# Quantised feed-forward in a stack of eight layers: convolution taps as diagonal matmuls, one batch's second half beside the next batch's first

**Trace summary.** One profiled execution on the slowest core, in us unless ns is written; L12 is line 12 of the kernel. 1 busy time (PEld: TensorE's weight loads), 2 busy tenths in 40 slices (PEclk: granted clock), 3 DMA queues, 4 the chain that ended last, 5 costly groups with the idle time before them and its releaser, 6 DMA issues. The chain is left out here.

```text
span 4871.0 us, 66698 instructions
## 1 busy us (share of the span) xinstructions
PE 3348.9 (69%) x17607; PEld 1668.2 (34%) x17733; DVE 2907.6 (60%) x7895; ACT 1703.0 (35%) x2353; POOL 1222.8 (25%) x1257
## 2 busy tenths in 40 slices
PE   3999995222347777776976777777228999962598
PEld 1343432111112222223653444444113434332365
DVE  2665665888648888895224555555736666635711
ACT  0454553222114433443214555455104545530011
POOL 3443320111254443410103222221023121100032
PEclk7999997555668888898997888888559999985599
DMA  4635420000154343511027888887033425211043
GB/s 114 115 76 95 84 53 18 0 0 0 43 115 100 79 91 82 100 30 41 0 37 205 229 224 229 227 236 229 26 63 68 64 52 81 40 57 39 18 101 72
DMA packets 198783, 430.23 MB, mean 88 GB/s; under 512 B 25392, under 2 KB 77456, under 8 KB 193696
## 3 DMA queue, kind: packets, MB, share of 16 engines
q1 hardware_dynamic: 192288, 417.74, 37.1%
q0 software_dynamic: 6144, 8.39, 1.0%
HBM read 265.38 MB, written 134.22 MB: 82 GB/s over the span
## 5 line engine op out<-in xcount | busy, mean ns | idle before, releaser
L420 DVE CUSTOM_DVE_ANT_0 A_sums<-A_p_ps,A_bias 128x512 bf16<-128x512 f32 x1536 | 1006.5, 687 | 559.4 <-PE A_p_ps L267 537.1
L493 ACT ACTIVATE A_probs<-A_p_ps 128x1024 f32<-128x1024 f32 x512 | 523.4, 1024 | 543.9 <-PE A_p_ps L285 542.4
L267 PE MATMUL A_p_ps<-A_k_stack,A_q_stack 96*128 96x512 bf16 x1536 | 535.2, 398 | 206.0 <-DVE A_nmax L420 190.9
L281 PE MATMUL A_p_ps<-A_q_stack,A_k_stack 99*128 99x512 bf16 x1536 | 473.1, 390 | 3.4 <-DMA A_q_stack<-A_m_row 2.2
L295 PE MATMUL A_oT_ps<-A_probs,A_v_aug 128*17 128x512 f32 x3072 | 428.9, 632 | 6.4 <-ACT A_probs L493 4.3
L493 ACT ACTIVATE A_probs<-A_probs 128x1024 f32<-128x1024 f32 x256 | 270.6, 1057 | 429.5 <-DVE A_probs L435 429.0
L1070 DVE CUSTOM_DVE_ANT_0 A_scores<-A_qk_ps,A_rel_in 128x384 f32<-128x384 f32 (+3 forms) x512 | 233.1, 487 | 214.8 <-PE A_qk_ps L955 126.5
L267 PEld LDWEIGHTS A_p_ps<-A_k_stack,A_q_stack 96*128 96x128 bf16 x1536 | 139.1, 99 | 625.6 <-DVE A_nmax L420 527.2
L978 PE MATMUL A_t_ps<-ident,A_scores 128*128 128x128 f32 x1280 | 226.8, 317 | 140.6 <-DVE A_probsT L1060 130.3
L435 DVE TENSOR_TENSOR A_probs<-A_p_ps,A_biasT 128x1024 f32<-128x1024 f32 x256 | 311.7, 1219 | 2.6 <-PE A_p_ps L281 2.5
L285 PE MATMUL A_p_ps<-A_biasT,ident_bf 128*128 128x512 bf16 x906 | 280.9, 380 | 7.0 <-issue 0.4
(11 more groups left out here) (343 smaller groups left out, 5591.8 us busy)
## 6 DMA issues: line engine op xcount, KB each, us to landing
A_parts_dram<-A_parts SPq DMA_DIRECT2D x48, 768.0 KB, 4.2
A_k_stack<-A_parts_dram SPq DMA_DIRECT2D x144, 256.0 KB, 9.9
A_q_stack<-A_parts_dram SPq DMA_DIRECT2D x144, 256.0 KB, 9.6
A_rel_dram<-A_rel_out SPq DMA_DIRECT2D x64, 512.0 KB, 4.5
A_rel_in<-A_rel_dram SPq DMA_DIRECT2D x64, 512.0 KB
A_rel_dram<-A_rel_out SPq DMA_DIRECT2D x64, 384.0 KB, 3.4
A_rel_in<-A_rel_dram SPq DMA_DIRECT2D x64, 384.0 KB, 4.3
A_ctxT<-in_ctxT SPq DMA_DIRECT2D x32, 512.0 KB, 11.8
```

Source lines behind the costliest of these rows:

```text
L267: nc.tensor.matmul(p1_ps[i % 2][:, :], q_stack[0:KS, a_par, j * GH + i, t * P:(t + 1) * P], k_stack[0:KS, a_par, j * GH + i, :], start=Tru ...
L281: last = nc.tensor.matmul(p2_ps[half][:, i % 2, :], k_stack[:, par, j * GH + i, kb * P:(kb + 1) * P], q_stack[:, par, j * GH + i, :], star ...
L420: nc.vector.tensor_tensor_reduce(out=sums[:, i % NX, :], in0=p1_ps[i % 2][:, :], in1=bias[:, (par + over) % NB, t, :], scale=-1.0, scalar= ...
L493: nc.scalar.activation(dst, src, ACT.Exp).then_inc(exp_done, 1)
```

**Timings so far.**

| what | before |
|---|---|
| median of three runs, us | 4882.21 |
| the profiled execution, us | 4872.73 |
| its span in the profile, us | 4871.0 |
| busy over the span: TensorE, VectorE, ScalarE, GpSimd | 69%, 60%, 35%, 25% |
| granted TensorE clock, mean of the span | 0.828 |

**Task.**

```python
def _L0_ffn_ref(x, w1, conv_w, conv_b, w2):
    ...
        def act_quant(x):
            scale = 127.0 / jnp.clip(jnp.max(jnp.abs(x), axis=-1, keepdims=True), 1e-05)
            return jnp.clip(jnp.round(x * scale), -128, 127) / scale

        def weight_quant(w):
            scale = 1.0 / jnp.clip(jnp.mean(jnp.abs(w)), 1e-05)
            return jnp.clip(jnp.round(w * scale), -1, 1) / scale

        def bit_linear(x, w):
            xq = x + jax.lax.stop_gradient(act_quant(x) - x)
            wq = w + jax.lax.stop_gradient(weight_quant(w) - w)
            return jnp.einsum('bsd,hd->bsh', xq, wq)

        def depthwise_conv1d(x_bcl, w, b):
            y = jax.lax.conv_general_dilated(x_bcl, w, window_strides=(1,), padding=[(1, 1)], dimension_numbers=('NCH', 'OIH', 'NCH'), feature_group_count=x_bcl.shape[1])
            return y + b[None, :, None]
        h = bit_linear(x, w1)
        h = depthwise_conv1d(h.transpose(0, 2, 1), conv_w, conv_b)
        h = h.transpose(0, 2, 1)
        h = jax.nn.silu(h)
        return bit_linear(h, w2)
...
x = x + _L0_ffn_ref(_layernorm(x, axis=-1), L0_ffn_w1, L0_ffn_conv_w, L0_ffn_conv_b, L0_ffn_w2)
```

**Modification.** The convolution becomes three f32 matmuls for each unit, with 128x128 diagonal matrices of the taps that ScalarE builds once, added up in PSUM; SiLU reads them there and adds the bias. ScalarE also makes the magnitudes, so that VectorE folds in one pass. The multiplication by the scales moves from GpSimd to VectorE. The work is laid out in frames of eight slots: in a slot TensorE projects one unit, convolves the unit before and contracts a rounded unit of the previous batch; VectorE multiplies, rounds, scales and folds one unit each, and the row work of the next batch is spread over the slots. The second product is gathered unit by unit in a tile that holds all four row blocks. Preparing the first batch's rows stands ahead of the weights, and the second weights are quantised in the first slot. Cut to its core:

```diff
+    LAG = 3
+    RING = 4
...
-                for c in range(HC):
-                    nc.gpsimd.tensor_tensor(act_out[:, c, :], act_out[:, c, :], sc_bc[:, :], ALU.mult).then_inc(u_done, 1)
...
-                        nc.vector.scalar_tensor_tensor(cv[:, k % 2, :], hs[:, k % 2, 0:S], taps[:, k, 0:1], cv[:, k % 2, :],
-                                                       op0=ALU.mult, op1=ALU.add).then_inc(tap0, 1)
...
-                        nc.vector.scalar_tensor_tensor(cv[:, k % 2, :], hs[:, k % 2, 2:S + 2], taps[:, k, 2:3], cv[:, k % 2, :],
-                                                       op0=ALU.mult, op1=ALU.add).then_inc(tap2, 1)
...
-                        nc.vector.scalar_tensor_tensor(peak[:, :], act_out[:, k, :], -1.0, peak[:, :] if k else act_out[:, 0, :],
-                                                       op0=ALU.mult, op1=ALU.max).then_inc(peak_step, 1)
...
-                        nc.scalar.activation(cv[:, c % 2, :], hs[:, c % 2, 1:S + 1], ACT.Identity, bias=conv_bias[:, c:c + 1],
-                                             scale=taps[:, c, 1:2]).then_inc(tap1, 1)
...
+        tap_diag = sb("tap_diag", [P, HC, 3, P], F32)
+        act_out = sb("act_out", [P, 2, HC, S], F32)
+        sizes, peak = sb("sizes", [P, 2, S], F32), sb("peak", [P, 2, S], F32)
+        hq = sb("hq", [P, RING, S], BF16)
+        y_ps = pb("y_ps", [P, TPB, D], F32)
...
+        def quantised(b, par, c, lag):
+            return (b - 1, 1 - par, c - lag) if c >= lag else (b - 2, par, c - lag + HC)
...
+        def frames(engine, frame):
+            frame(-1, 1, range(HC))
+            frame(0, 0, range(HC))
+            frame(1, 1, range(HC))
+            with engine.Fori(0, (B - 4) // 2) as twice:
+                for k in range(2):
+                    frame(twice * 2 + 2 + k, k, range(HC))
+            frame(B - 2, 0, range(HC))
+            frame(B - 1, 1, range(HC))
+            frame(B, 0, range(HC))
+            frame(B + 1, 1, range(LAG + 2))
...
+            def project(b, par, c):
+                if c == 0:
+                    pe.wait_ge(xqT_ready, b + 1)
+                if not isinstance(b, int) or unit(b, c) >= 2:
+                    pe.wait_ge(h_scaled, unit(b, c) - 1).then_inc(apart_pe, 1)
+                if isinstance(b, int) and unit(b, c) == 0:
+                    pe.wait_ge(w_ready, 1)
+                for k in range(DC):
+                    last = nc.tensor.matmul(h_ps[c % 2][:, :], w1_q[:, k, c * P:(c + 1) * P], xqT[:, par, k, :],
+                                            start=k == 0, stop=k == DC - 1)
+                last.then_inc(h_done, 1)
+            def convolve(b, c):
+                if isinstance(b, int) and unit(b, c) == 0:
+                    pe.wait_ge(tap_diags, 1)
+                pe.wait_ge(h_scaled, unit(b, c) + 1).then_inc(apart_pe, 1)
+                if not isinstance(b, int) or unit(b, c) >= 2:
+                    pe.wait_ge(silu_done, unit(b, c) - 1)
+                for k in range(3):
+                    last = nc.tensor.matmul(cv_ps[c % 2][:, :], tap_diag[:, c, k, :], hs[:, c % 2, k:k + S],
+                                            start=k == 0, stop=k == 2)
+                last.then_inc(conv_done, 1)
...
+            def contract(b, c):
+                if c == 0 and (not isinstance(b, int) or b >= 1):
+                    pe.wait_ge(y_read, b * TPB)
+                pe.wait_ge(hq_ready, unit(b, c) + 1).then_inc(apart_pe, 1)
                 for t in range(TPB):
+                    last = nc.tensor.matmul(y_ps[:, t, :], hq[:, c % RING, t * P:(t + 1) * P], w2_q[:, c, :],
+                                            start=c == 0 and t % 2 == 0, stop=c == HC - 1 and t % 2 == 1)
+                last.then_inc(y_done, 1)
+            def frame(b, par, slots):
+                for c in slots:
+                    after = (b, par, c + 1) if c < HC - 1 else (b + 1, 1 - par, 0)
+                    if exists(after[0]) and c < HC - 1:
+                        project(*after)
+                    if exists(b):
+                        convolve(b, c)
+                    if c == 1 and exists(b - 1):
+                        peaks(b - 1, 1 - par)
+                    if c == 2 and exists(b - 1):
+                        scales(b - 1)
+                    if c == 6 and exists(b + 1):
+                        rows_in(b + 1)
+                    if c == HC - 1 and exists(after[0]):
+                        project(*after)
+                    bq, _, cq = quantised(b, par, c, LAG + 1)
+                    if exists(bq):
+                        contract(bq, cq)
+            frames(pe, frame)
...
+            def scale(b, par, c):
+                if c == 0:
+                    dve.wait_ge(inv_ready, b + 1)
+                dve.wait_ge(h_done, unit(b, c) + 1).then_inc(apart_dve, 1)
+                if not isinstance(b, int) or unit(b, c) >= 2:
+                    dve.wait_ge(conv_done, unit(b, c) - 1)
+                nc.vector.tensor_tensor(hs[:, c % 2, 1:S + 1], h_ps[c % 2][:, :], inv_bc[:, par, :], ALU.mult).then_inc(h_scaled, 1)
+            def fold(b, par, c):
+                dve.wait_ge(size_done, unit(b, c) + 1).then_inc(apart_dve, 1)
+                if c:
+                    dve.wait_ge(folded, unit(b, c))
+                nc.vector.tensor_tensor(peak[:, par, :], sizes[:, c % 2, :],
+                                        peak[:, par, :] if c else sizes[:, 0, :], ALU.max).then_inc(folded, 1)
...
+            def quantise(b, par, c):
+                if c == 0:
+                    dve.wait_ge(sc_ready, b + 1)
+                nc.vector.tensor_tensor(act_out[:, par, c, :], act_out[:, par, c, :], sc_bc[:, par, :], ALU.mult).then_inc(u_done, 1)
+            def round_unit(b, par, c):
+                dve.wait_ge(u_done, unit(b, c) + 1).then_inc(apart_dve, 1)
+                if not isinstance(b, int) or unit(b, c) >= RING:
+                    dve.wait_ge(y_done, unit(b, c) - RING + 1)
+                nc.vector.tensor_scalar(hq[:, c % RING, :], act_out[:, par, c, :], MAGIC, -MAGIC, ALU.add, ALU.add).then_inc(hq_ready, 1)
+            def out_rows(b, par):
+                dve.wait_ge(y_done, (b + 1) * HC)
+                dve.wait_ge(sc2_ready, (b + 1) * 2)
                 for t in range(TPB):
                     tile = x_sb[:, bass.ds(b * TPB + t, 1), :]
+                    nc.vector.scalar_tensor_tensor(tile, y_ps[:, t, :].rearrange("p (a n) -> p a n", a=1), inv2[:, par, t:t + 1],
                                                    tile, op0=ALU.mult, op1=ALU.add).then_inc(y_read, 1)
...
+            def frame(b, par, slots):
+                for c in slots:
+                    after = (b, par, c + 1) if c < HC - 1 else (b + 1, 1 - par, 0)
+                    bq, pq, cq = quantised(b, par, c, LAG)
+                    if exists(bq):
+                        quantise(bq, pq, cq)
+                    if exists(after[0]) and (c == HC - 1 or exists(b)):
+                        scale(*after)
+                    if exists(bq):
+                        round_unit(bq, pq, cq)
+                    before = (b, par, c - 1) if c else (b - 1, 1 - par, HC - 1)
+                    if exists(before[0]):
+                        fold(*before)
+                    if isinstance(b, int) and b == 0 and c == 0:
+                        second_weights()
+                    if c == 1 and exists(b - 1):
+                        batch_scales(b - 1, 1 - par)
+                    if c == LAG + 1 and exists(b - 2):
+                        out_rows(b - 2, par)
+                    if exists(b + 1) and exists(b):
+                        if c == 0:
+                            stats_of(b + 1)
+                        if c == 2:
+                            normalise(b + 1)
+                        if c == 3:
+                            row_scales(b + 1)
+                        if c == 5:
+                            quantise_rows(b + 1)
+            frames(dve, frame)
...
+            def silu(b, par, c):
+                act.wait_ge(conv_done, unit(b, c) + 1).then_inc(apart_act, 1)
+                nc.scalar.activation(act_out[:, par, c, :], cv_ps[c % 2][:, :], ACT.Silu, bias=conv_bias[:, c:c + 1]).then_inc(silu_done, 1)
+                act.wait_ge(silu_done, unit(b, c) + 1).then_inc(apart_act, 1)
+                if not isinstance(b, int) or unit(b, c) >= 2:
+                    act.wait_ge(folded, unit(b, c) - 1)
+                nc.scalar.activation(sizes[:, c % 2, :], act_out[:, par, c, :], ACT.Abs).then_inc(size_done, 1)
...
+            for c in range(HC):
+                for k in range(3):
+                    last = nc.scalar.activation(tap_diag[:, c, k, :], ident[:, :], ACT.Copy, scale=taps[:, c, k:k + 1])
+            last.then_inc(tap_diags, 1)
...
```

(142 more changed lines are left out.)

124 lines of the change are left out of this document (27 added, 97 removed).

**After the run.** New time over old: 0.956, so faster.

The changed kernel takes 4667.61 us (median of four runs, 4661.96 to 4671.65) against 4882.42 us for the kernel before in the same runs: 0.956 of it, 95% interval 0.9548 to 0.9571. That is 214.8 us less.

What follows compares the result with a forecast made beforehand. TensorE was to become the first feed-forward stage's bound: 33 us plus 4 of waits, 37 us a batch, 296 against 482 us for eight, drain and earlier start about cancelling. Forecast 4696 us, 8 in 10 between 4655 and 4750.

Steps and rivals of the forecast that it cites:

- The bound moves from VectorE to TensorE: First feed-forward stage: TensorE, at 33 us a batch, replaces VectorE, left with 29 us, as the bound.
- The convolution's size: TensorE, first feed-forward stage: 24 f32 matmuls of 512 columns a batch at 0.99 us each, 23.8 us.
- The other matmuls: TensorE's present 17.6 us a batch, at a granted clock of 0.56, should halve to 9 us.
- The waits: First feed-forward stage: unequal slots and waits between TensorE and VectorE cost about 4 us more, making 37 us a batch.
- The clock: TensorE's dense work gets the attention stage's 0.99; if it stays lower, 63 us a batch, about 4920 us; slower: 0.03.
- GpSimd and VectorE: VectorE's rounding, stretched to 1.48 us beside GpSimd's 1.44 us multiplications, is freed to its shortest, 0.41 us.
- Start and end: The last batch's drain adds some 17 us; preparing rows while the weights load gives about as much back.
- The sum: Eight batches of the stage at 37 us, 296 us against 482 us, giving a kernel time of 4696 us.

**Why the prediction held, and which of its terms were off.**

**The main cause.** The stage fell from 518.5 to 302.9 us, because a batch now follows the one before after 32.0 us instead of 60.2: its second half (from the finished maximum to the addition to x) runs beside the next batch's first half, and VectorE, which set the pace, has less to do. Kernels that undo one part each, or two, were timed, each beside the kernel before:

| kernel | time, us | less than the kernel before beside it, us | stage, us | mean interval, us |
|---|---|---|---|---|
| before | 4882.4 | | 518.5 | 60.2 |
| changed | 4667.6 | 214.8 | 302.9 | 32.0 |
| changed, second half of a batch back behind its first half | 4747.5 | 140.0 | 388.3 | 45.5 |
| changed, taps back on ScalarE and VectorE | 4720.4 | 167.1 | 365.0 | 40.7 |
| changed, both of these | 4772.0 | 115.2 | 406.0 | 48.6 |
| changed, multiplication back on GpSimd | 4731.5 | 154.4 | 342.9 | 37.1 |
| changed, convolution's operands in bf16 | 4629.6 | 257.9 | 272.8 | 28.6 |

The rest of the program behind this stage took 3568 to 3579 us in six of the profiled executions and 3598 in the one with the multiplication on GpSimd, so a single part is read from the stage. Three parts of the change make the gain, and they lean on each other. Taken out of the finished kernel, the overlap of the halves is worth 85 us of the stage and the taps on TensorE 62. With both taken out the stage is still 112.5 us shorter than before, more than half of the gain; that remainder is the multiplication taken from GpSimd, the fold in one pass, the contraction unit by unit, the small work moved to ScalarE and the earlier start. Beside that remainder, the taps alone bring 18 us (406.0 - 388.3) and the overlap alone 41 (406.0 - 365.0), and together 103: overlapped halves are only as short as the longer engine list, and matmul taps take work from VectorE's list.

**The bound moves from VectorE to TensorE: right.** I forecast 33 us a batch for TensorE and 29 for VectorE. In five batches of the steady part TensorE is busy 157.1 of 169.7 us and VectorE 131.8, 26.4 us a batch. VectorE's 29 was added up from the lengths of its passes, but passes without a wait start before the one ahead has ended: four of them, 2.44 us by their lengths, start at 882.97 and are followed by the next pass at 885.09, 2.12 us later. With the convolution's operands in bf16, all else the same, the stage took 30 us less, and the interval fell to 28.6 us.

**The convolution's size: the term that was off.** I took 0.99 us for an f32 matmul of 512 columns, from two that the profile of before shows as 1.98 us together. In the changed kernel three take 2.57 us from start to start, 0.857 us each, so a batch has 20.6 us of convolution and not 23.8. The clock is not the reason, as the granted clock around those two is 1.00 (1318 to 1321 us). Two at 0.857 us are 1.71; a record of three shows 2.74 us where the next matmul starts after 2.57, so its end overlaps what follows by 0.17, and one directly behind a wait shows 2.84, another 0.10. That makes 1.98. In a stream the distance between two starts is the cost. The Trainium skill, in "FP8 and Floating Point Precision", section "TensorE Precision Notes", says that true f32 takes four passes through the array; this trace agrees, since 0.857 us is four times the 0.215 us that a bf16 matmul of 512 columns takes in it (two in 0.43 us).

**The other matmuls: nearly right.** I halved the present 17.6 us to 9. A slot, in which TensorE convolves one unit, projects one and contracts one, is 3.44 us without waits, 27.5 us for eight; the three small groups of a batch add about 0.45, 0.86 and 1.35 us (slots of 3.88, 4.30 and 4.37 us, the last of them without the projection that follows later). That is 30.2 us, 9.6 of it outside the convolution.

**The waits: right.** I allowed 4 us a batch. Four batches in the middle took 34.2 us each, 4.0 above 30.2, and the next 32.7. About 2 us in a batch is one wait, in which TensorE stands before the first contraction until VectorE has emptied the result tile, and behind it a convolution ran at the lower clock in two of the first four batches that have this wait (4.43 and 4.12 us instead of 2.74).

**The clock: right.** I feared that TensorE might stay at half its clock, for 4920 us. The granted clock in the middle of the stage rose from 0.56 to 0.98, that is, from near 1.2 to near 2.4 GHz. (The 4920 counted the last batch's drain, but neither the 17 us that the earlier start gives back nor the 4 us of waits a batch; with both it is 4935.) It rose early: it is 0.55 from 806 to 814 us, in which the first convolution shows 4.60 us, and 1.00 from 814 to 852 us, in which the second shows 2.74.

**GpSimd and VectorE: right, and it mattered more than the sum said.** I wrote that the rounding would fall from 1.48 to its shortest, 0.41 us, once GpSimd no longer multiplied beside it; its median is now 0.417. With the multiplication alone put back on GpSimd the kernel took 4731.5 us, and the stage 342.9 us instead of 302.9: rounding and fold took up to 1.48 and 1.76 us beside it. VectorE, rid of the multiplication, was still busy 26.1 us a batch, against 26.4; it handed its results over later, and two of TensorE's waits grew from 8.4 to 26.3 us in five batches. The Trainium skill, in "SBUF — State Buffer", section "SBUF: two separate sides", describes a pair of ports that VectorE and GpSimd lock against each other for whole instructions, and says that of VectorE's passes those with two SBUF inputs and those in a two-port mode take part. This case's trace agrees: the fold, with two SBUF inputs, was held up, and the scaling, with one of its two in PSUM, kept its 0.69 us.

**Start and end: nearly right.** I set 17 us for the last batch's drain (what its second half takes with no next batch beside it) against as much gained by preparing rows while the weights load. The start gave 19.4 us. From the last batch's first fold to the end of the stage the kernel needs 47.0 us, 15 more than an interval.

**The sum: partly luck.** 4696 us was forecast and 4667.6 measured, 28.8 us lower. The convolution alone explains 8 x 3.2 = 25.6 us, but that this comes so near to the whole is chance. From the first fold to the end of the stage I had 8 x 37 + 17 = 313 us, and it took 271.2, 42 less: the first two intervals, 25.6 and 30.2 us, are short because little or nothing of a second half runs beside them, and the sum had charged them in full. The other way, I set the kernel before at 482 us for that part, eight full intervals, and it took 467.4, as its last batch is shorter too (46.2 us).

What stays open: the remainder, 115 us of the whole time and the largest share of the gain, was not divided by runs into its parts. The multiplication was put back only in the finished kernel, where it costs the stage 40 us. By the traces, multiplications, rounding, contraction and addition to x of a batch take 10.8 us instead of 18.1 in the kernel with overlap and matmul taps undone, and one of two fold passes, 0.68 us for each of eight units, is gone.

**What to carry to other kernels.**

When two dependent halves of a batch each leave engines idle, laying the second beside the next batch's first half is worth what the longest engine list leaves over; so count the lists first, and move work until they are level, even if, as with a diagonal matmul, the new engine does many times the arithmetic. Of matmuls in a trace take the distance of two starts as the cost, not the merged length. The same holds of VectorE's passes. An elementwise pass given to GpSimd isn't free for VectorE: look at the shortest, the median and the longest of VectorE's passes beside it. In the kernel before it was the median of the rounding that was stretched (1478 ns, shortest 414); with only the multiplication put back on GpSimd the median was 418 ns and only the longest, 1484, told it.

**What the runs showed of the hardware that I had not expected.**

A VectorE pass over 128x4 numbers took 1.22 us in the median beside GpSimd's multiplications, seven times its 0.17 us elsewhere, while a reduction of 128x1024 next to it kept its 1.21 us. So it is not the size of a pass that decides whether it is held up; that its kind does is what these rows suggest. And TensorE, without a convolution for 18.5 us of a batch when the halves were apart, ran the first convolution of the next batch in 2.81 or 2.84 us in five of seven batches, near its best 2.74, and in 4.53 and 4.51 us in the other two. In the changed kernel waits of 2.15, 2.14 and 2.14 us were followed by convolutions of 4.43, 4.12 and 2.74 us. An idle stretch did not by its length foretell the clock behind it.
